# A macaron block (FFN, attention, FFN): VectorE adds a batch's last row before the next scaling, row sums of one tile move into attention's last step, ScalarE's first normalized rows one step earlier

## The diff under test

In step 0 of the batches that are neither first nor last, VectorE does `attn_residual` of the last row block of the batch before ahead of `attn_scale(b + 1, 0)`, not behind it. The row sums and means of the second FFN's tile 3 (`ffn_stats`, `ffn_mv`) are taken before VectorE's last residual of attention, between `attn_scale(B, 1)` and `ffn_xl`, instead of in tile 0. In the first FFN's tile 14, GpSimd computes batch 0's scale and shift behind pair 1 instead of pair 2, and ScalarE applies them from step 3 on instead of step 4.

```diff
@@ GpSimd, ffn_tile
-                    if j == 2 and first_batch == 0:
+                    if j == 1 and first_batch == 0:
                         attn_shift(0, rstd, neg_shift)
@@ ScalarE, ffn_tile
-                    at = j - (UNITS - 1 - NB)
+                    at = j - (UNITS - 2 - NB)
                     if 0 <= at < NB and first_batch == 0:
                         attn_xn(0, 2 * at)
                         attn_xn(0, 2 * at + 1)
@@ VectorE, ffn_tile
                 late = 1 if first else 0
-                if first:
-                    ffn_stats(L, Lx, 1 - q)
-                    ffn_stats_wait(L, base)
                 for j in range(PAIRS):
                     step = j - late
                     ffn_weighted(T, q, j)
                     if j == 0 and first_batch == 0:
                         attn_ln(0, 2)
-                    elif j == 0 and first:
-                        ffn_mv(L, 1 - q)
@@ VectorE, attn_batch
                         attn_item(("v", 3), 0, 0, True)
-                    elif not last and i == 0:
-                        attn_scale(b + 1, 0)
                     if i >= 1:
                         attn_residual(b, p, i - 1)
                     elif not first:
                         attn_residual(b - 1, 1 - p, QB - 1)
+                    if not first and not last and i == 0:
+                        attn_scale(b + 1, 0)
@@ VectorE, between attention and the second FFN
             attn_scale(B, 1)
+            ffn_stats(TILES + 3, 3, 1)
             ffn_xl(TILES + 1, 1)
+            ffn_stats_wait(TILES + 3, TILES)
+            ffn_mv(TILES + 3, 1)
             attn_residual(B - 1, 1, QB - 1)
             ffn(TILES)
```

## The computation

```python
x = x + 0.5 * ffn(layernorm(x))     # 16 experts, top 4 by sigmoid(x @ gate_w.T) + gate_b,
                                    # h = silu(x @ gate_e.T) * (x @ up_e.T), y += c_e * (h @ w2_e.T), and a shared expert
x = x + attn(layernorm(x))          # q, k, v by 128x128 weights; rotary q and k; causal softmax(q k^T / sqrt(128)) v
x = x + 0.5 * ffn(layernorm(x))     # the same FFN again
```

## Baseline

| | us |
|---|---|
| median of 3 runs | 815.38 |
| the profiled execution's own time | 816.33 |
| its span in the trace | 814.5 |
| PE busy | 802.5 (99%) |
| DVE busy | 722.9 (89%) |
| ACT busy | 600.1 (74%) |
| POOL busy | 615.2 (76%) |

### Its profile

How to read it: one execution, slowest core, us unless ns; L and a number is a source line. 1 busy time by engine, 2 the same in 40 slices (tenths; PEclk the granted TensorE clock), 3 DMA queues, 4 the chain that set the end, 5 groups by cost and what they waited for, 6 DMA issues and landing times. The chain is left out here.

```text
span 814.5 us, 15848 instructions
## 1 busy us (share of the span) xinstructions
PE 802.5 (99%) x4066; PEld 657.1 (81%) x4066; DVE 722.9 (89%) x2027; ACT 600.1 (74%) x1495; POOL 615.2 (76%) x560
## 2 busy tenths in 40 slices
PE   8999999999999999999999999999999999999998
PEld 7677777777778767899999998777777777777887
DVE  6899999999999988788888888789999999999986
ACT  5777788888786677776676766778788778886664
POOL 6777777777777679888888884477777777777764
PEclk9999999999999999999999999999999999999999
DMA  7567788878877746643333450556676776666653
GB/s 231 137 175 210 211 246 237 243 233 243 219 207 209 206 123 163 159 140 83 100 96 112 145 150 20 159 148 188 183 201 194 195 202 197 179 177 173 184 143 94
DMA packets 93480, 140.83 MB, mean 173 GB/s; under 512 B 10352, under 2 KB 39648, under 8 KB 93408
## 3 DMA queue, kind: packets, MB, share of 16 engines
q1 hardware_dynamic: 93408, 140.03, 61.6%
HBM read 112.67 MB, written 18.93 MB: 162 GB/s over the span
## 5 line engine op out<-in xcount | busy, mean ns | idle before, releaser
L633 POOL TENSOR_TENSOR h_l<-probT,h_h 128x512 fp32r<-128x512 f32 x254 | 330.0, 1302 | 137.4 <-ACT h_h L857 135.1
L857 ACT ACTIVATE h_h<-probT 128x512 fp32r<-128x512 f32 (+1 forms) x285 | 179.4, 629 | 58.2 <-DVE probT L1326 28.6
L1798 PE MATMUL bank<-xh,w_h 128*128 128x512 f32 x545 | 218.7, 401 | 2.4 <-DVE prob L1316 1.4
L1798 PE MATMUL bank<-xh,w_l 128*128 128x512 f32 x545 | 214.2, 393 | 0.0
L1798 PE MATMUL bank<-xl,w_h 128*128 128x512 f32 x545 | 213.8, 392 | 0.0
L920 ACT ACTIVATE bank<-bank 128x512 f32<-128x512 f32 x252 | 146.2, 580 | 68.5 <-PE bank L1798 65.9
L1326 DVE TENSOR_TENSOR probT<-prob,bank 128x512 f32<-128x512 f32 x255 | 172.6, 677 | 15.3 <-POOL h_l L633 3.6
L1316 DVE TENSOR_TENSOR prob<-bank,qkT 128x512 f32<-128x512 f32 x252 | 171.3, 680 | 15.6 <-ACT bank L920 11.2
L1798 PEld LDWEIGHTS bank<-xh,w_h 128*128 128x128 f32 x545 | 102.3, 188 | 40.5 <-DVE probT L1329 7.2
L1798 PEld LDWEIGHTS bank<-xh,w_l 128*128 128x128 f32 x545 | 102.3, 188 | 23.3
L1798 PEld LDWEIGHTS bank<-xl,w_h 128*128 128x128 f32 x545 | 102.3, 188 | 21.2
(11 more groups left out here) (143 smaller groups left out, 1340.5 us busy)
## 6 DMA issues: line engine op xcount, KB each, us to landing
qkT<-comb_rows SPq DMA_DIRECT2D x190, 256.0 KB, 5.2
qkT<-comb_rows SPq DMA_DIRECT2D x124, 128.0 KB, 3.0
rows<-comb_rows SPq DMA_DIRECT2D x28, 512.0 KB, 7.1
stage<-stage SPq DMA_DIRECT2D x64, 128.0 KB, 3.0
X<-in_x SPq DMA_DIRECT2D x16, 256.0 KB, 3.1
stage<-in_x_t SPq DMA_DIRECT2D x16, 256.0 KB, 6.7
x_t<-stage SPq DMA_DIRECT2D x16, 256.0 KB, 4.5
X<-x_rows SPq DMA_DIRECT2D x64, 64.0 KB, 5.8
```

The source lines that it names most:

```text
L633: nc.gpsimd.tensor_tensor(lo, f, hi.bitcast(F32), ALU.subtract).then_inc(done, 1)
L857: return nc.scalar.activation(dst, src, ACT.Copy)
L1798: return nc.tensor.matmul(dst, lhsT, rhs, start=start, stop=stop)
```

## Expected

TensorE was taken to bound attention. Six delays of 1.97 us gave 11.8 us, less about 0.9 for the other parts, +10.9; with a little won back behind stalls, +10.1, 825.5 us, range 820.5 to 831.0.

## On the chip

Run time went up by 1.2%.

| | before | after |
|---|---|---|
| median, us | 815.38 (5 runs, 814.72 to 815.74) | 825.03 (5 runs, 823.11 to 827.24) |
| ratio, 95% interval | | 1.0122 (1.0102 to 1.0142) |
| the profiled execution's own time / its span | 816.33 / 814.5 | 827.24 / 825.5 |

The changed kernel is slower by 9.65 us, 1.2%. Lines behind VectorE's routing code stand 2 to 5 lines earlier in the changed kernel: L1648 is the scaling (L1653 before), L1674 the residual (L1679), L1653 the low half (L1658), and L1796 the matmul (L1798).

A forecast was written before the change was run, and what follows sets the result against it.

The forecast's parts named there:

- TensorE's idle time in attention is lost one for one: Attention: TensorE is busy for 39.84 of 40 us, so any time it idles there adds equally to the kernel.
- What the forecast let TensorE win back behind the stalls: Attention, behind each stall: TensorE may win a little back, taking the sum of +10.9 us to +10.1.
- the residual could not start earlier: Step 0, batches 1 to 6: at 350.22 VectorE was idle, waiting for TensorE's product, so the residual moved first starts no earlier.
- the scaling starts 1.97 us later: Step 0, batches 1 to 6: VectorE's scaling starts at about 350.57 instead of 348.60.
- all of this reaches TensorE: Step 0, six batches: ScalarE's copies and TensorE's next product move by the full 1.97 us, 11.8 us in all.
- a side branch: Step 0, six batches: if the scaling runs in 0.7 us at its new place instead of 1.16, the loss is 9 us.
- The idle 0.40 us: Before the product with the probabilities at 350.70: TensorE's idle time, ending with ScalarE's copy, read as no slack.
- the two other parts save 0.9 us together: Second FFN's opening and batch 0's rows: moving the means and having the rows earlier take together about 0.9 us off.
- TensorE's 0.6 us wait for the first rows: Batch 0 of attention: having its rows earlier may take away TensorE's one wait of 0.6 us for them.
- The waits of 0.4 us at a time: Second FFN's opening: TensorE waits for VectorE's products 0.4 us at a time; the means leave this stretch.
- a swap that costs nothing: Attention, step 0: the case where the swap costs nothing and the two small savings leave 814.6 us.
- The rival: Attention, step 0: product with v lands early enough, swap costs nothing, 814.6 us; chance of within 0.2% was 0.04.

## Looking back

### Why the prediction was right, and which terms were off

The forecast was 825.5 us in a range of 820.5 to 831.0; 825.03 was measured. The main cause is the order of VectorE's residual and scaling in step 0 of batches 1 to 6. The residual has to wait for TensorE's product with v of the batch before; scaling behind it inherits that wait, of 1.52 us in the trace, ScalarE's copies come later by it, and TensorE stalls for them. With that swap alone in the old kernel the time rose by 8.4 us (ratio 1.0098, 1.0082 to 1.0115), and with the swap undone and everything else of the change kept it was 0.9997 of before (0.9986 to 1.0007). These two runs, and the others named here, were timed in a later series, in which the kernel before took 814.22 us.

- **That TensorE's idle time in attention is lost one for one: right.** It idled 0.34 us of the 155 between 345 and 500 us before and 8.82 after. With the swap the distance from one batch to the next grew by 1.31 us (25.28 against 23.96, the mean of the first five swapped steps), for stalls of TensorE's matmuls of 1.37 to 1.45 us (1.41 on average), where TensorE had idled 0.08 us in batch 1 before. What the forecast let TensorE win back behind the stalls, 0.8 us in all, can hardly be seen.
- **That the residual could not start earlier: right.** It stood at 350.22 with 0.46 us of idle time ahead of it, and after the swap at 350.27 on the same clock, with 1.52 us of idle time. Idle time ahead of an instruction that ends with another engine says that the instruction was not held by its own engine's queue; moving it forward can't move it in time. What it does move is everything behind it.
- **That the scaling starts 1.97 us later: right,** 1.93 on the same clock.
- **That all of this reaches TensorE: the mis-sized term.** Six times 1.97 us gave 11.8; the traces show 1.31 on average over the first five, 7.9 for six. Of the 1.93 us, 0.47 came back because the scaling itself took 0.69 us at its new place and not 1.16. The forecast had named this as a side branch, 9 us, and built the sum on the longer one. Another 0.1 us came back because the way to TensorE was not quite without slack. The idle 0.40 us on which the forecast rested that reading stood at TensorE's weight loads; its matmuls ran until 350.62 (349.85 and 0.77 us), and the product with the probabilities began at 350.70, 0.14 us behind the copy that ended at 350.56. In the changed kernel it began 0.05 us behind that copy (351.75 and 351.80). Two rows of the kernel before:

```profile
349.85 0.77 PE L1798 MATMUL bank<-qkT 128*128 128x384 f32 x3
...
350.70 0.48 PE L1798 MATMUL bank<-stage,probT 128*128 128x128 f32 x2
```

- **That the two other parts save 0.9 us together: not shown.** Alone they moved the time by 0.65 us in the median, with an interval that holds no change. That GpSimd and ScalarE prepare batch 0 one step earlier took away TensorE's 0.6 us wait for the first rows, but the first FFN's tile 14 became shorter by 0.2 us only (16.64 against 16.83 between two fixed statistics of VectorE). In the opening of the second FFN no gain shows; that stretch, from the last scaling to the second tile's routing weights, took 16.7 to 17.7 us whether the sums had moved or not. The waits of 0.4 us at a time that moving them was to shorten came to 0.8 us in the kernel before and 1.0 in the changed one, and to 0.4 both with the two parts alone and with the swap alone, where the sums had not moved. (By its own 0.9 us, the time that the forecast gave for a swap that costs nothing should have been 814.5 us, and not 814.6.)
- **The rival, that the product with v would land earlier once the residual stood first: refuted.** With only the residual's wait put ahead of the scaling, and no instruction moved, the kernel was 6.0 us slower (ratio 1.0065, 1.0049 to 1.0081). A second rival, that the loss hangs on ScalarE copying the high half ahead of the probabilities, was refuted too: with the copies in the other order the swap still cost 8.7 us, and TensorE waited 1.26 us at the next product instead.

That the forecast came within 0.5 us of the time is partly luck: it put the stalls too high by more than the savings, and nothing in it stood for the 1 to 2 us that the runs lost beyond the stalls; the two cancel in part. The 7.9 us of stalls less 0.2 is 7.7; 9.65 was measured for the whole change, and 8.4 in the later series for the swap alone. What fills the rest is shown only in part. In the profiled execution the stretch with the sixth swapped step is longer by 3.14 us, not 1.31: the stall there was 1.75 us, and TensorE then ran at half clock for 3.4 us. The swap alone showed the same (3.18 us, the same stretch at half clock). With ScalarE's copies reordered, where that step's stalls were 0.26 and 1.35 us, the clock stayed full and the stretch grew by 1.57. Windows view of that kernel behind the stall:

```profile
478.00:482.00 4.00, 4.00 (x26) 3.52 (x27) 3.45 (x10) 2.61 (x7) 0.79 (x1) 1.00 0.30 71
```

The half clock is thus worth about 1.6 us where it comes (an estimate: 3.18 less 1.57, across two kernels). It does not come in each execution. Of the five executions of the changed kernel, the only one with a mean granted clock of 1.0 took 823.11 us, 7.7 over the kernel before, and the three with 0.998 took 824.58 to 827.24. The four of the swap alone do not follow this: 822.48 us at 0.997 (the one that was traced), 821.56 and 823.36 at 0.999, 822.75 at 1.0. The time from the transpose of the second FFN's first routing weights to the end was 302.7 to 306.8 us over all six traces in no order that follows the edits, so the 1.5 us that the changed kernel's trace lost there is not put down to the change. How much each gave to the median of 9.65 stays open.

### What to carry to other kernels

Before an instruction is moved ahead of another on an in-order engine, look at what it waits for: idle time ahead of it that ends with a different engine (the brackets in the timeline) is a wait which everything placed behind it will share. Here the scaling, for which other engines were waiting, had been done while TensorE's product was still on its way, and that was its right place. And where a chain has next to no slack (ScalarE waited for the scaling, TensorE for ScalarE) the price of a delay can be estimated before the run, as the delay times the number of occurrences, less what an instruction gains by its new place: here 1.93 less 0.47 less 0.1, near the 1.31 us that each batch became longer. The slack is to be read at TensorE's matmuls and not at its weight loads.

### What the runs showed of the hardware

- VectorE's scaling, an operation with two SBUF inputs, took 1.16 to 1.28 us in step 0 of the kernel before, where a 128x512 GpSimd operation ran as it began (and 1.70 us in step 1, at 351.88, beside another that had just begun). It took 0.69 us in the changed kernel, where it began beside GpSimd's 128x8 power (1.65 us long, from 349.40 to 351.05). In the kernel before, the scaling began at 348.60 inside GpSimd's subtraction of 347.92 to 349.20. This timeline of the kernel before also shows the small GpSimd operation behind it at 0.65 us, where it takes 0.21 in the changed kernel:

```profile
347.92 1.28 POOL L792 TENSOR_TENSOR xn<-stage 128x512 f32<-128x512 f32 x1
...
349.17 0.65 POOL L771 TENSOR_TENSOR var_eps<-mv,eps 128x8 f32<-128x8 f32 x1
```

  The Trainium skill, in "SBUF — State Buffer", section "SBUF: two separate sides", states that VectorE and GpSimd lock a shared pair of ports for a whole instruction when VectorE has two SBUF inputs and GpSimd reads SBUF. The wide case agrees with it: 0.60 us of overlap, and an end 0.56 us behind GpSimd's. The case beside the 128x8 power does not: the scaling was through at 350.95, 0.10 us before GpSimd's instruction ended, in its full speed of 0.69 us. The measurement decides here, with the reservation that ends on GpSimd are rough.
- TensorE's granted clock fell to half (1.2 GHz) about 0.5 us behind an idle 1.75 us in a stream that was otherwise busy, in the same step of two kernels; behind stalls of 1.37 to 1.45 us in five other batches, and behind 0.26 and 1.35 us in the same step of a third kernel, it stayed at full. The Trainium skill, in "TensorE: Matmul & The Clock Gate", section "Part 1: The HAM clock gate", states that the clock is gated by how busy the array has been of late; the fall behind the longest of the six stalls agrees with that.
